# Query stage of an attention and feed-forward layer on eight cores: staging buffers, PSUM banks and the place of the squared lengths

## What was changed

Eight staging buffers take the place of four, with a semaphore each. The heads rotate over banks 4, 5, 0 and 1 instead of 4 and 5; banks 0 and 1 are shared with the projection, so waits are added where one follows the other. The sum of squares of a head is done three heads later, over four buffers of squares instead of two; those of heads 61 to 63 are done in the key stage, behind its first tile. The key stage's first tile uses banks 3 to 5 instead of 0 to 2, and the tiles behind it alternate accordingly. TensorE's wait for the small tables is put ahead of the first transpose. A few waits at the start of the attention are exchanged between banks.

```diff
         self.v_qsq, self.p_qn, self.v_qm = s("v_qsq"), s("p_qn"), s("v_qm")
-        self.d_q = [s(f"d_q{i}") for i in range(4)]
+        self.d_q = [s(f"d_q{i}") for i in range(8)]
...
     def tensor_program(self, t):
-        t.wait_ge(self.pre_ld, 64)
-        t.wait_ge(self.v_init, 2)
         self.q_tensor(t)
...
         self.cqbf = [self.at(f"cqbf{i}", TOP + 77824 + 2048 * i, QP, BF16) for i in range(4)]
-        self.QTst = [self.at(f"QTst{i}", TOP + 86016 + 1024 * i, 512, BF16) for i in range(4)]
-        self.qsq = [self.at(f"qsq{i}", TOP + 141984 + 1024 * i, 512, BF16) for i in range(2)]
-        self.qrot = self.at("qrot", TOP + 144032, 512, F32)
+        self.QTst = [self.at(f"QTst{i}", TOP + (86016, 142016)[i // 4] + 1024 * (i % 4), 512, BF16) for i in range(8)]
+        self.qsq = [self.at(f"qsq{i}", TOP + 146112 + 1024 * i, 512, BF16) for i in range(4)]
+        self.qrot = self.at("qrot", TOP + 150208, 512, F32)
         self.x = [self.at(f"x{i}", TOP + 152960 + 16384 * i, 16 * 512, BF16) for i in range(2)]
...
                     sp.wait_ge(self.v_qr, v_n)
-                sp.dma_start(out=self.qts[h][:, c * 512:(c + 1) * 512], in_=self.QTst[k % 4][:]).then_inc(self.d_q[k % 4], 16)
+                sp.dma_start(out=self.qts[h][:, c * 512:(c + 1) * 512], in_=self.QTst[k % 8][:]).then_inc(self.d_q[k % 8], 16)
+    def head_bank(self, k):
+        return self.pb[(4, 5, 0, 1)[k % 4]]
...
                 t.wait_ge(self.a_cqn, 8)
+                t.wait_ge(self.pre_ld, 64)
+                t.wait_ge(self.v_init, 2)
             for cc in range(8):
...
                 t.wait_ge(self.a_cqt, 4 * (c + 1))
-            if k >= 2:
-                a_n, v_n = self.q_count(k - 2)
+                if c < 3:
+                    t.wait_ge(self.a_cqn, 2 * (4 * (c + 1) + 3))
+            if k >= 4:
+                a_n, v_n = self.q_count(k - 4)
                 t.wait_ge(self.a_q, a_n)
-                if (k - 2) % NH >= 14:
+                if (k - 4) % NH >= 14:
                     t.wait_ge(self.v_qr, v_n - 2)
             for cc in range(8):
-                mm = t.matmul(self.pb[4 + k % 2], self.wq[:, cc * D + h * 128:cc * D + (h + 1) * 128],
+                mm = t.matmul(self.head_bank(k), self.wq[:, cc * D + h * 128:cc * D + (h + 1) * 128],
                               self.cqT[c % 2][:, cc * 512:(cc + 1) * 512], start=cc == 0, stop=cc == 7)
             mm.then_inc(self.p_q, 1)
-            if k:
-                norm(k - 1)
-        def norm(k):
-            t.wait_ge(self.v_qsq, k + 1)
-            if k:
-                t.wait_ge(self.v_qm, k)
-            t.matmul(self.pb[7], self.onesb[:], self.qsq[k % 2][:], start=True, stop=True).then_inc(self.p_qn, 1)
+            if k >= 3:
+                self.q_norm(t, k - 3)
...
                 t.wait_ge(self.a_cqn, 2 * (4 * c + ts - 2 - (2 if c == 1 and ts < 2 else 0) + 1))
+                if c >= 2 and ts == 0:
+                    a_n, v_n = self.q_count(NH * (c - 1) - 1)
+                    t.wait_ge(self.a_q, a_n)
+                    t.wait_ge(self.v_qr, v_n - 2)
                 for dc in range(16):
...
             head(3, h)
-        norm(63)
+    def q_norm(self, t, k):
+        t.wait_ge(self.v_qsq, k + 1)
+        if k:
+            t.wait_ge(self.v_qm, k)
+        t.matmul(self.pb[7], self.onesb[:], self.qsq[k % 4][:], start=True, stop=True).then_inc(self.p_qn, 1)
...
             if h < 14:
-                if k >= 4:
-                    a.wait_ge(self.d_q[k % 4], 16 * (k // 4))
-                    a.wait_ge(self.v_qsq, k - 3)
-                a.activation(out=self.QTst[k % 4][:], in_=self.pb[4 + k % 2], func=AF.Copy, scale=SCALE).then_inc(self.a_q, 1)
+                if k >= 8:
+                    a.wait_ge(self.d_q[k % 8], 16 * (k // 8))
+                    a.wait_ge(self.v_qsq, k - 7)
+                a.activation(out=self.QTst[k % 8][:], in_=self.head_bank(k), func=AF.Copy, scale=SCALE).then_inc(self.a_q, 1)
                 return
...
                 a.wait_ge(self.v_qr, 3 * (2 * c + h - 14))
-            a.activation(out=self.qrot[0:64, :], in_=self.pb[4 + k % 2][64:128, :], func=AF.Copy, scale=-SCALE).then_inc(self.a_q, 1)
-            a.activation(out=self.qrot[64:128, :], in_=self.pb[4 + k % 2][0:64, :], func=AF.Copy, scale=SCALE).then_inc(self.a_q, 1)
+            a.activation(out=self.qrot[0:64, :], in_=self.head_bank(k)[64:128, :], func=AF.Copy, scale=-SCALE).then_inc(self.a_q, 1)
+            a.activation(out=self.qrot[64:128, :], in_=self.head_bank(k)[0:64, :], func=AF.Copy, scale=SCALE).then_inc(self.a_q, 1)
...
             if h >= 14:
-                ps = self.pb[4 + k % 2]
+                ps = self.head_bank(k)
                 if h == 14:
...
                 v.wait_ge(self.v_qr, v_n - 1)
-                if k >= 4:
-                    v.wait_ge(self.d_q[k % 4], 16 * (k // 4))
-                v.tensor_add(self.QTst[k % 4][:], self.jq[:], self.qrot[:]).then_inc(self.v_qr, 1)
+                if k >= 8:
+                    v.wait_ge(self.d_q[k % 8], 16 * (k // 8))
+                v.tensor_add(self.QTst[k % 8][:], self.jq[:], self.qrot[:]).then_inc(self.v_qr, 1)
                 v.wait_ge(self.v_qr, v_n)
...
                 v.wait_ge(self.a_q, a_n)
-            if k >= 2:
-                v.wait_ge(self.p_qn, k - 1)
-            v.tensor_mul(self.qsq[k % 2][:], self.QTst[k % 4][:], self.QTst[k % 4][:]).then_inc(self.v_qsq, 1)
-        def largest(k):
-            c, h = divmod(k, NH)
-            v.wait_ge(self.p_qn, k + 1)
-            v.reduce_max(self.qmx[:, 4 * h + c:4 * h + c + 1], self.pb[7], axis=AX.X).then_inc(self.v_qm, 1)
+            if k >= 4:
+                v.wait_ge(self.p_qn, k - 3)
+            v.tensor_mul(self.qsq[k % 4][:], self.QTst[k % 8][:], self.QTst[k % 8][:]).then_inc(self.v_qsq, 1)
...
             for h in range(NH):
+                if c > 1 or h >= 3:
+                    self.q_largest(v, NH * (c - 1) + h - 3)
                 square(c - 1, h)
-                if c > 1 or h:
-                    largest(NH * (c - 1) + h - 1)
-        largest(63)
+    def q_largest(self, v, k):
+        c, h = divmod(k, NH)
+        v.wait_ge(self.p_qn, k + 1)
+        v.reduce_max(self.qmx[:, 4 * h + c:4 * h + c + 1], self.pb[7], axis=AX.X).then_inc(self.v_qm, 1)
...
         sp.wait_ge(self.v_qm, 64)
+        for q in range(8):
+            sp.wait_ge(self.d_q[q], 16 * 8)
         sp.dma_start(out=self.kvlw[:], in_=self.kvlw_d).then_inc(self.kg_ld, 16)
...
         t.wait_ge(self.wkv_ld, 80)
-        t.wait_ge(self.v_qm, 64)
+        t.wait_ge(self.a_q, self.q_count(61)[0])
         for k in range(8):
...
                 i = 4 * k + j
-                b0 = 3 * ((5 * k + j) % 2)
+                b0 = 3 * ((5 * k + j + 1) % 2)
                 if j >= 2:
...
                     tr(i - 1)
-            b0 = 3 * ((5 * k + 4) % 2)
+                elif k == 0:
+                    for q in range(61, 64):
+                        self.q_norm(t, q)
+                    t.wait_ge(self.a_q, 72)
+                    t.wait_ge(self.v_qr, 24)
+                    t.wait_ge(self.v_qm, 64)
+            b0 = 3 * ((5 * k + 5) % 2)
             t.wait_ge(self.a_kvn, 3 * (4 * k + 3))
...
             if i == 0:
-                for q in range(4):
-                    a.wait_ge(self.d_q[q], 16 * 16)
+                for q in range(8):
+                    a.wait_ge(self.d_q[q], 16 * 8)
             a.copy(ct3[:, 0:8, c0:c0 + 128], self.bt6[:].rearrange("p (cc t) -> p cc t", cc=8)).then_inc(self.a_ct, 1)
...
     def kv_vector(self, v):
+        for q in range(61, 64):
+            self.q_largest(v, q)
         v.wait_ge(self.kg_ld, 32)
...
                 b = i % 2
-                b0 = 3 * ((5 * k + j) % 2)
+                b0 = 3 * ((5 * k + j + 1) % 2)
                 if k and j in (1, 2):
...
-        for q in range(4):
-            sp.wait_ge(self.d_q[q], 16 * 16)
         sp.wait_ge(self.p_kr, 16)
...
             elif u == 0:
-                t.wait_ge(self.a_kvn, 96)
+                t.wait_ge(self.v_kr, 48)
+                t.wait_ge(self.a_kr, 32)
+            elif u == 2:
+                t.wait_ge(self.v_kn, 16)
             for kb, q0, c0, w in subs:
...
                 elif blk == 0:
-                    t.wait_ge(self.v_kr, 48)
-                    t.wait_ge(self.a_kr, 32)
+                    t.wait_ge(self.a_kvn, 96)
             for i, (kb, q0, c0, w) in enumerate(subs):
...
                     t.wait_ge(self.a_l, blk)
-                else:
-                    t.wait_ge(self.v_kn, 16)
             for i, (kb, q0, c0, w) in enumerate(subs):
```

More of the change, by code:

```diff
@@ L848, in att_tensor @@
             if vt in (3, 6):
-                self.kr_norm(t, 14 + vt // 6, 5)
+                self.kr_norm(t, 14 + vt // 6, 2)
         scores(0)
@@ L964, in att_vector @@
             if vt in (4, 7):
-                self.kr_largest(v, 14 + vt // 7, 5)
+                self.kr_largest(v, 14 + vt // 7, 2)
         bound(0)
```

## What the kernel has to compute

```python
cq = layernorm(x @ W_dq) * q_ln_w + q_ln_b             # 2048 -> 1024
Q, Qr = cq @ W_uq, rope(cq @ W_qr)                      # 14 plain heads, 2 rotated, 128 wide
ckv = layernorm(x @ W_dkv) * kv_ln_w + kv_ln_b          # 2048 -> 1365
Kn, V = split(ckv @ W_ukv)
Kr = rope(x @ W_kr)
attn = softmax(causal([Q, Qr] @ [Kn, Kr].T / sqrt(128)))
x = layernorm(x + (attn @ V) @ W_o.T)
x = layernorm(x + ((silu(x @ w_gate * s_gate) * (x @ w_up * s_up)) @ w_down) * s_down)
```

## Where the time went without the edit

| | us |
|---|---|
| median of 3 runs | 5211.65 (5210.92 to 5265.4) |
| profiled execution | 5213.52 |
| its span, slowest core | 5212.0 |
| spans of the eight cores | 5200.9 to 5212.0 |
| TensorE busy in the span | 4883.7 (94%) |
| VectorE busy | 1223.8 (23%) |
| ScalarE busy | 1292.3 (25%) |
| GpSimd busy | 313.4 (6%) |

### Profiler output for the unedited kernel

One profiled execution on the slowest core, in us unless ns is written; L12 is line 12 of the kernel. 1 busy time (PEld: TensorE's weight loads), 2 busy tenths in 40 slices (PEclk: granted clock), 3 DMA queues, 4 the chain that ended last, 5 costly groups with the idle time before them and its releaser, 6 DMA issues.

```text
span 5212.0 us, 64793 instructions; the slowest of 8 cores (5200.9 to 5212.0 us)
## 1 busy us (share of the span) xinstructions
PE 4883.7 (94%) x24480; PEld 2398.0 (46%) x24944; DVE 1223.8 (23%) x2158; ACT 1292.3 (25%) x2003; POOL 313.4 (6%) x595
## 2 busy tenths in 40 slices
PE   6789999999999999799999999999989999999897
PEld 2335446555555555344444444444444444444343
DVE  3345552332322323144111111011121111110111
ACT  1223335555555556522101011000001010110000
POOL 1000000000000000000000000111100000001110
PEclk9899999999999999899999999999999999999998
DMA  8312321010101100655222222446432222225353
GB/s 153 77 57 45 67 53 35 14 26 18 23 17 21 25 13 19 144 169 162 75 75 77 77 77 77 140 139 234 141 117 77 75 75 77 77 77 174 129 199 132
DMA packets 149578, 451.13 MB, mean 87 GB/s; under 512 B 30624, under 2 KB 57376, under 8 KB 138528
## 3 DMA queue, kind: packets, MB, share of 16 engines
q0 software_dynamic: 85104, 323.68, 21.7%
q1 hardware_dynamic: 64176, 123.28, 7.3%
HBM read 311.26 MB, written 56.62 MB: 71 GB/s over the span
## 4 chain that ended last, share of the span: by engine, by line
PE 87%; DVE 5%; issue 3%; DMA 3%; ACT 2%; DVEq 0%; POOL 0%; ACTq 0%; SPq 0%; POOLq 0%
PE pq L1229 34%; PE pq L1254 17%; PE pq L594 6%; PE pq L787 6%; PE pq L777 5%; PE pq L842 4%; PE pq L1061 4%; PE pq L812 4%; PE pq L834 4%; PE pq L373 1%; DMA qts<-QTst 1%; DMA wdq<-wdq_d 1%; PE pq L347 1%; DVE V L937 1%; ACT P L893 0%
## 5 line engine op out<-in xcount | busy, mean ns | idle before, releaser
L1229 PE MATMUL pq<-fA,ring 128*128 128x512 bf16 x4014 | 882.3, 380 | 17.9 <-DVE bns L1337 13.6
L1229 PE MATMUL pq<-X,ring 128*128 128x512 bf16 x4013 | 879.8, 379 | 6.5 <-ACT x1Tst L1080 1.8
L893 ACT ACTIVATE P<-pq,nch 128x512 bf16<-128x512 f32 x1088 | 737.7, 687 | 544.3 <-PE pq L812 534.9
L1229 PEld LDWEIGHTS pq<-fA,ring 128*128 128x128 bf16 x4096 | 401.3, 98 | 498.9 <-issue 17.3
L1229 PEld LDWEIGHTS pq<-X,ring 128*128 128x128 bf16 x4096 | 400.7, 98 | 485.0 <-issue 2.2
L1271 ACT ACTIVATE gT<-pq,sgt_sb 128x512 f32<-128x512 f32 x256 | 175.8, 687 | 1560.5 <-PE pq L1229 1560.5
L1254 PE MATMUL pq<-ring,fB 128*128 128x512 bf16 x2006 | 446.6, 382 | 18.6 <-DVE tmp L1325 16.3
L787 PE MATMUL pq<-wuv,ckvT 128*128 128x256 bf16 (+1 forms) x2816 | 417.0, 274 | 5.1 <-ACT ckvT L647 4.2
L842 PE MATMUL pq<-P,onesb 128*128 128x512 bf16 (+3 forms) x1269 | 409.5, 347 | 7.0 <-ACT lnl L868 2.0
L812 PE MATMUL pq<-Q,K 128*128 128x512 bf16 (+3 forms) x1255 | 404.1, 347 | 0.6
L834 PE MATMUL pq<-P,V 128*128 128x512 bf16 (+3 forms) x1194 | 381.4, 346 | 19.8 <-DVE P L954 15.7
(11 more groups left out here) (124 smaller groups left out, 3310.8 us busy)
## 6 DMA issues: line engine op xcount, KB each, us to landing
ring<-wd POOLq DMA_DIRECT2D x256, 512.0 KB, 3.5
ring<-wg POOLq DMA_DIRECT2D x128, 512.0 KB, 3.4
ring<-wu POOLq DMA_DIRECT2D x128, 512.0 KB, 3.4
x<-xc POOLq DMA_DIRECT2D x40, 512.0 KB, 14.6
xr<-xq SPq DMA_DIRECT2D x16, 1024.0 KB, 7.9
x1s<-x SPq DMA_DIRECT2D x16, 1024.0 KB, 5.2
qts<-QTst SPq DMA_DIRECT2D x64, 128.0 KB, 1.8
Q<-qts SPq DMA_DIRECT2D x16, 512.0 KB, 3.8
```

Of the source, the lines that this page charges most:

```text
L893: a.activation(out=self.P[u % 4][:], in_=self.pb[u % 3], func=AF.Exp, bias=self.nch[:, b:b + 1], scale=1.0).then_inc(self.a_p, 1)
L1229: mm = t.matmul(self.pb[4 * (ic % 2) + 2 * half + tt], self.ring[slot % RING][:, hc * 128:(hc + 1) * 128], self.x1T[cp][:, hc * TP + tt * ...
```

## Forecast, written ahead of the run

The prediction took TensorE's waits in the query stage, the first 379 us, as what to relieve. Its terms, 14 + 5 + 2 + 1 = 22 us, gave 5190 us, range 5172 to 5206.

## On the chip

New time over old: 0.996, so close to no change.

| | before | after |
|---|---|---|
| median of 22 executions, us | 5370.33 (lowest 5210.92) | 5197.02 (lowest 5190.60) |
| undisturbed executions, after / before | | 0.996, 95% interval 0.994 to 0.9979 |
| profiled execution, us | 5213.52 | 5193.44 |
| span of the slowest core, us | 5212.0 (core 6) | 5191.9 (core 1) |
| span of core 6, us | 5212.0 | 5189.8 |

In some executions of either kernel one die ran at a lower clock, which lifts the median of before here; the ratio leaves them out. Of the 5211.65 us that stood before the change the ratio takes 21 us, with an interval of 11 to 31 us: faster, by less than 1%. The mean span of the eight cores in the two profiled executions fell from 5207.0 to 5186.1 us.

A forecast was written before the change was run, and what follows sets the result against it.

The forecast's parts named there:

- if the stores overlapped freely: Query stage, first chunk, 124 to 184 us: all 28 us of waits would go, kernel at 5176 us; no chance given.
- the gaps: TensorE in the query stage: lag of three heads removes some 25 gaps of 0.21 us, 5 us gained.
- chunk boundaries: Query stage: waits behind the rotated heads move to the next projection, which needs their banks; 2 us gained.
- The wait of 17.5 us for the mask table: Start of the query stage: worth nothing, as the first weights' last quarter ends TensorE's wait only at 51.10 us.
- the buffers give back 14: First chunk's heads: store 6 holds back head 14 instead of 10; projection near 171 us, not 184.62; 14 us gained.
- The wait at a chunk's start stays: Query chunk's start: the 4.37 us wait mostly stays, its maximum still standing behind VectorE's last layer norm.
- The key stage starts some 8 us sooner for nothing: End of query stage: tables load only after the last maximum, first transpose hardly before 399.72 us; 1 us gained.
- Against it: Deeper store bursts delay loads, gaining nothing there; late tables hold the key stage 10 us longer: about 5217 us.

## Afterwards

### Where the prediction was right, and the step that failed

The forecast was 5190 us, 22 us less than before, in a range of 5172 to 5206 us, with 0.94 on a change within 1%. Measured were 5197.02 us as the median and a ratio of 0.996 (0.994 to 0.9979), which is 21 us of the time before. On the mean of the eight cores the span fell by 20.9 us; on core 6, the slowest before, by 22.2 us.

The main cause of the gain is that, in the first chunk of queries, ScalarE waits for landed stores in fewer of the 16 heads. From the first head to the projection behind the heads, core 6 took 76.3 us before and 60.9 us after. With eight buffers and nothing else of the change it took 61.0 us, and the kernel ran at 0.9979 of the time before; with the rest of the change on four buffers 69.7 us, and 0.9982. The means of the eight cores are 74.3, 61.1, 61.6 and 70.1 us, so the buffers are worth 13 us there. From that projection to the first transpose of the key stage core 6 took 215.1 us before and 206.1 us after: with the banks and the lag on four buffers 204.4 us, with the buffers alone 213.3 us. So this part of the gain comes from the banks and the lag. Of its 9.0 us, 7.3 us are left at the key stage's first matmul with the weights of the rotated key heads (`wkr`), 7.0 us on the mean.

**The step that failed** is the pricing of waits; the order of events held. The forecast took the stalled stores for 28 us of waiting and said that, if the stores overlapped freely, these 28 us would go. With the whole change in place and the loads beside the stores held back, so that the stores did land quickly, 40.4 us of the heads' 76.3 us went on core 6 (38.4 us on the mean of the cores), and the kernel gained 46 us, where the forecast had 36 for that case. Of them 27.8 us were idle time of TensorE, as priced. The other 12.6 us were matmul time, which the forecast put at nothing: for the same work TensorE was busy for 44.8 us at a granted clock of 0.78 before, and for 32.2 us at 1.00 without the stall. In the sum of the forecast the term that was mis-sized is the gaps, 5 us, where 3.4 us were there to be had. On the mean of the eight cores the terms came out as 13.2, 5.8 and 1.2 us, where the forecast had 14, 7 (gaps and chunk boundaries) and 1. That the price of the waits did not hurt the sum more is in part luck: its largest term was worked out from the landing of one store and not from the waits, and half of what core 6 gained there, 7.7 of 15.4 us, was matmul time.

Step by step:

- *The wait of 17.5 us for the mask table is worth nothing, as the weights come later anyway.* It held. Its time turned into waiting for the weights, 25.9 us of waits in all against 26.4 us, and the last quarter was awaited until 52.91 us instead of 51.10 us. The heads began 1.75 us later on core 6, and 0.3 us earlier on the mean of the cores. No run moved this wait alone.
- *Of the 28 us of waits in the first chunk the buffers give back 14, since stores land no earlier.* It held: 15.3 us on core 6 with the buffers alone, 12.7 us on the mean of the cores. The stores went on landing some 9 us apart, and eight buffers moved the line at which they hold things up by four heads: VectorE could write head 14 at 168.00 us, when the store of head 6 had landed, where before ScalarE wrote head 10 at 167.62 us, and the projection followed 2.9 us later, where the forecast had some 3. What bounds the stores was shown by holding back the key stage's weight loads until the 16 heads were done: the median time of a store to landing fell from 34.0 to 4.2 us (stores issued from 100 to 145 us), the heads took 35.9 instead of 60.9 us, and the kernel 5170.07 us, 0.9912 of the time before. The store is slow because of the traffic beside it.

  On such sharing the Trainium skill, in "DMA: Bandwidth & Descriptors", section "Queues, rings and completion order", says that each DMA engine takes turns between the queue rows that have work, one packet at a time. The landing times above agree with stores in one queue having to share with loads in another; the turns themselves no run here shows.

- *The lag removes about 25 gaps of 0.21 us, 5 us.* The mechanism was right, the size off: on core 6 there were 16 such gaps, 3.4 us, and after the change none.
- *The wait at a chunk's start stays.* It held: 4.37 us became 4.04 us, as the maximum still stands behind the last layer norm on VectorE. The waits behind the rotated heads moved to the next projection (5.36 and 3.26 us on core 6) and to the last chunk's first head (3.89 us). No run shows the 2 us of these boundaries by themselves. Together with the gaps they made 5.8 us on the mean of the cores, where the forecast had 7: this is what is left at the first matmul with `wkr` when the last three sums are put back ahead of the key stage.
- *The key stage starts some 8 us sooner for nothing, since its tables load after the last maximum: 1 us.* It held. With the last three sums put back ahead of its first tile, the stage began 7.5 us later on core 6 by the count from the projection (10.2 us on the mean of the cores), its first transpose 0.6 us (3.2 us), and by the first matmul with `wkr` 1.2 us were left on the mean. After the change VectorE's first layer norm of the stage waited 6.34 us for the second table, and TensorE 5.26 us for that layer norm.
- *Against it: deeper bursts delay the loads, and late tables hold the key stage 10 us longer.* Neither came on that scale. The key weights landed in 38.6 us (median) as against 39.2 us, and the first table in 4.0 us against 7.0 us; the table that VectorE waited for ate up the early start of the stage and did not put it behind.

One thing the forecast did not see, and an expectation missed by it: with four banks and four buffers I had TensorE run far enough ahead for a projection at 176 us, and it started at 181.5 us. VectorE takes a head's maximum only behind the square of the head two later, and TensorE's next sum waits for that maximum; so TensorE stays two heads ahead of the staging, whatever the banks allow. I take this to cost the whole change little, because its projection waits for the last rotated head on VectorE in any case (5.36 us); no run tests it.

### What to carry to other kernels

When a buffer waits for a store, find out whether the store is slow by itself or by what runs beside it. More buffers move the stall by as many heads as are added, here four heads and 13 us (15 us on core 6); moving the loads that cause it, by one wait, took away the stall and another 25 us of that stretch. Price a stall by what the stretch takes with it and without it, and not by the idle time alone: here the matmuls behind the waits were slower too. And follow every wait that is removed to the next event that does not move: the table ahead of the first matmul and the early start of the key stage both ended in front of a load.

### What the runs showed of the hardware

Stores of 128 KB that land in a median of 4.2 us took 34.0 us, the time behind earlier stores included, while the weight loads ran, though the DMA engines moved about the same, 148 and 147 GB/s, over 108 to 185 us.

TensorE paid twice for the stall, in waits and in clock: the granted clock of that stretch was 0.82, against 0.96 with the loads held back. Before the change, eight matmuls of 128x512 behind a wait of 6.31 us took 3.62 us at a granted clock of 0.50, where eight others took 1.89 us at 1.00; these are its levels of 1.2 and 2.4 GHz.

```profile
114.24 1.89 PE L373 MATMUL pq<-cqT,wq 128*128 128x512 bf16 x8
...
135.80 0.59 PE L383 MATMUL pq<-qsq,onesb 128*128 128x512 bf16 x1 [6.31 <-DVE qmx L505]
...
137.03 3.62 PE L373 MATMUL pq<-cqT,wq 128*128 128x512 bf16 x8
```
